# Reordering each engine's work within a batch of a graph attention kernel, with one low part moved from VectorE to GpSimd

**Trace summary.** How to read it: one execution, slowest core, us unless ns; L and a number is a source line. 1 busy time by engine, 2 the same in 40 slices (tenths; PEclk the granted TensorE clock), 3 DMA queues, 4 the chain that set the end, 5 groups by cost and what they waited for, 6 DMA issues and landing times.

```text
span 409.9 us, 8942 instructions; the slowest of 8 cores (407.1 to 409.9 us)
## 1 busy us (share of the span) xinstructions
PE 365.1 (89%) x3519; PEld 293.8 (72%) x3519; DVE 323.0 (79%) x696; ACT 316.4 (77%) x548; POOL 291.5 (71%) x251
## 2 busy tenths in 40 slices
PE   7569787989899898989989898989989898998995
PEld 2238566867788686867868687777868686886894
DVE  3997697969888796969878796988879697977601
ACT  1683969788787988888798878878898888868722
POOL 1842497959688696959878695978869695974621
PEclk9698899999999999999999999999999999999999
DMA  5320010202011020201111030201001010101011
GB/s 130 133 79 0 1 53 2 102 2 86 20 54 51 32 74 1 104 2 54 53 51 54 2 104 0 69 38 53 1 14 40 2 52 2 53 3 51 2 53 53
DMA packets 5370, 17.68 MB, mean 43 GB/s; under 512 B 592, under 2 KB 1104, under 8 KB 5328
## 3 DMA queue, kind: packets, MB, share of 16 engines
q1 hardware_dynamic: 5184, 16.91, 11.7%
q10 hardware_dynamic: 144, 0.20, 0.3%
HBM read 8.72 MB, written 8.39 MB: 42 GB/s over the span
## 4 chain that ended last, share of the span: by engine, by line
DVE 45%; ACT 23%; PE 17%; issue 8%; POOL 3%; DMA 2%; ACTq 0%; DVEq 0%; POOLq 0%
DVE energy L551 23%; ACT prob L806 8%; DVE prob_pair L598 6%; ACT wide L806 5%; ACT prob_pair L818 5%; PE bank_a L411 5%; PE zpsums L353 4%; ACT zt L854 4%; PE energy L321 4%; DVE stat L540 4%; DMA x_sb<-in_x 2%; DVE q_mov L623 2%; DVE q_sta L628 2%; DVE ut_lo L602 2%; DVE nbias_up L556 2%
## 5 line engine op out<-in xcount | busy, mean ns | idle before, releaser
L551 DVE TENSOR_SCALAR_CACHE_REDUCE energy<-energy,nbeta 128x1024 f32<-128x1024 f32 x126 | 161.5, 1284 | 45.4 <-PE energy L321 45.3
L353 PE MATMUL zpsums<-ut,prob 128*128 128x129 f32 x1016 | 142.1, 282 | 0.9 <-POOL ut L996 0.9
L353 PEld LDWEIGHTS zpsums<-ut,prob 128*128 128x128 f32 x1016 | 125.0, 193 | 1.2 <-POOL ut L996 1.1
L1006 POOL TENSOR_TENSOR prob_pair<-wide,prob_pair 128x1024 bf16<-128x1024 f32 x45 | 95.9, 2131 | 2.0 <-ACT prob_pair L818 1.9
L806 ACT ACTIVATE prob<-energy,nbias 128x1024 f32<-128x1024 f32 x63 | 70.2, 1115 | 25.3 <-DVE energy L551 23.7
L349 PE MATMUL zpsums<-ut_hi,prob_pair 128*128 128x129 f16 x476 | 87.7, 222 | 0.7 <-DVE ut_lo L602 0.6
L806 ACT ACTIVATE wide<-energy,nbias_up 128x1024 f32<-128x1024 f32 x60 | 66.8, 1113 | 27.9 <-DVE nbias_up L556 27.9
L351 PE MATMUL zpsums<-ut_hi,prob_pair 128*128 128x129 f16 x476 | 87.8, 220 | 0.0
L350 PE MATMUL zpsums<-ut_lo,prob_pair 128*128 128x129 bf16 x476 | 87.7, 219 | 0.0
L321 PE MATMUL energy<-q_mov,q_sta 128*128 128x512 f16 x252 | 75.3, 381 | 3.5 <-ACT wide L806 1.5
L977 POOL TENSOR_TENSOR hid_lo<-hid,hid_hi 128x512 f16<-128x512 f32 x30 | 34.1, 1157 | 54.4 <-ACT hid_hi L812 54.4
(11 more groups left out here) (159 smaller groups left out, 610.1 us busy)
## 6 DMA issues: line engine op xcount, KB each, us to landing
x_sb<-in_x SPq DMA_DIRECT2D x15, 512.0 KB, 3.4
out_y<-xhy SPq DMA_DIRECT2D x15, 512.0 KB, 2.7
x_sb<-in_x SPq DMA_DIRECT2D x2, 256.0 KB, 5.6
out_y<-xhy SPq DMA_DIRECT2D x1, 256.0 KB, 3.0
out_y<-xhy SPq DMA_DIRECT2D x2, 128.0 KB, 1.9
first_sb<-in_first ACTq DMA_DIRECT2D x1, 192.0 KB, 5.7
more_sb<-in_more SPq DMA_DIRECT2D x1, 131.5 KB, 5.1
```

What stands on the lines that cost most here:

```text
L353: mm = pe.matmul(z, prob_f32(b, n)[:, cols], ut[:, b % 2, n, :], start=(n == 0), stop=(n == T - 1))
L551: lowest = dve.tensor_scalar(e_block(b, k)[:, :], e_block(b, k)[:, :], nbeta[:, :], None, ALU.mult, ALU.min, accum_out=nbias[:, k:k + 1])
L1006: pool.tensor_tensor(prob_lo(b, n), wide[:, n, :], prob_hi(b, n), ALU.subtract).then_inc(pool_lo_done, 1)
```

**Timings so far.**

| what | value |
|---|---|
| time, median of 3 runs | 410.96 us (410.85 to 411.42) |
| the profiled execution's own time | 411.66 us |
| its span, slowest core | 409.9 us (cores 407.1 to 409.9) |
| busy over the span: PE, DVE, ACT, POOL | 365.1, 323.0, 316.4, 291.5 us |
| mean granted TensorE clock, cores | 0.978 to 0.990 |
| chain of work that ended last, by engine | DVE 45%, ACT 23%, PE 17%, issue 8%, POOL 3% |

**Reference program.**

```python
h = maximum(layernorm(x), 0)              # x: (128 batches, C=128, N=1024), float32
# per batch b; wq: (32, C); adj (C, C) serves as wv and as wt
q = wq @ h[b]                             # (32, N)
energy = q.T @ q                          # (N, N)
attn = softmax(energy, axis=-1)
attn = attn / (1e-9 + attn.sum(axis=0, keepdims=True))
x_v = wv @ h[b] + bv[:, None]
x_r = x_v @ attn                          # (C, N)
t = wt @ (h[b] - x_r) + bt[:, None]
t = batch_norm(t)                         # a scale and an offset for each channel
out[b] = x[b] + h[b] + maximum(t, 0)
```

**Patch.** Two things are changed. The low part of block 0's probabilities is made by GpSimd, where it was made by VectorE; the semaphore of VectorE's part goes away and the count of GpSimd's goes from three a batch to four. And within a batch of the loop each of the four engines does its work in another order. The operations, their shapes and their number stay as they were.

```diff
--- before.py
+++ after.py
@@ -201,7 +201,6 @@
         ut_lo_done = sem("ut_lo_done")
         act_hi_done = sem("act_hi_done")
         pool_hi_done = sem("pool_hi_done")
-        dve_lo_done = sem("dve_lo_done")
         pool_lo_done = sem("pool_lo_done")
         limit_ready = sem("limit_ready")
         limit_step = sem("limit_step")
@@ -247,7 +246,7 @@
             return act_hi_done, 3 * (b - 1) + (1, 2, None, 3)[n]
 
         def lo_written(b, n):
-            return (pool_lo_done, 3 * (b - 1) + n) if n else (dve_lo_done, b)
+            return pool_lo_done, 4 * (b - 1) + n + 1
 
         def halves(g):
             return slice(g * HALF, (g + 1) * HALF)
@@ -490,24 +489,30 @@
                     transform(0, 0)
 
             for c in range(2, B):
-                for k in range(T):
-                    energies(c, k)
-                    if k:
-                        attend(c - 1, k - 1)
-                    else:
-                        attend(c - 2, T - 1)
-                    if k == 1:
-                        transform(c - 2, 1)
-                    elif k == 2 and has(c + 1):
-                        project_q(c + 1, 0)
-                    elif k == 3 and has(c + 1):
-                        project_q(c + 1, 1)
-                    elif k == 4:
-                        project_u(c, 0)
-                    elif k == 5:
-                        transform(c - 1, 0)
-                    elif k == 6:
-                        project_u(c, 1)
+                energies(c, 0)
+                energies(c, 1)
+                attend(c - 2, T - 1)
+                attend(c - 1, 0)
+                attend(c - 1, 1)
+                energies(c, 2)
+                if has(c + 1):
+                    project_q(c + 1, 0)
+                energies(c, 3)
+                transform(c - 2, 1)
+                attend(c - 1, 2)
+                energies(c, 4)
+                attend(c - 1, 3)
+                project_u(c, 0)
+                energies(c, 5)
+                if has(c + 1):
+                    project_q(c + 1, 1)
+                attend(c - 1, 4)
+                energies(c, 6)
+                attend(c - 1, 5)
+                energies(c, 7)
+                project_u(c, 1)
+                transform(c - 1, 0)
+                attend(c - 1, 6)
 
 
             attend(LAST - 1, T - 1)
@@ -539,6 +544,12 @@
 
                 dve.bn_stats(stat[:, g, :], x_sb[:, b % SLOTS, halves(g)]).then_inc(stat_step, 1)
 
+            def both_stats(b):
+                dve.wait_ge(stats_done, b)
+                dve.wait_ge(x_in[b % SLOTS], 16 * (b // SLOTS + 1))
+                for g in range(2):
+                    stats(b, g)
+
             def aggregate(b):
                 dve.wait_ge(stat_step, 2 * b + 2)
                 if b:
@@ -592,10 +603,6 @@
                                          u_bank(b, g)[:, :].rearrange("p (t c) -> p t c", c=P), kappa[:, :],
                                          c_scaled[:, None, :].to_broadcast([P, HB, P]),
                                          ALU.mult, ALU.add).then_inc(u_raw_done, 1)
-
-            def low_prob(b, n):
-                dve.wait_ge(*hi_written(b, n))
-                dve.tensor_tensor(prob_lo(b, n), wide[:, n, :], prob_hi(b, n), ALU.subtract).then_inc(dve_lo_done, 1)
 
             def low_ut(b):
                 dve.wait_ge(ut_hi_done, b)
@@ -730,9 +737,7 @@
                 if k in (2, 4, 7):
                     invert_colsum(0, (0, 2, 4)[(2, 4, 7).index(k)])
                 row_max(1, k)
-                if k == 2:
-                    low_prob(1, 0)
-                elif k == 5:
+                if k == 5:
                     split_q(2, 0)
                     invert_rowsum(1, 0)
                 elif k == 6:
@@ -746,30 +751,31 @@
                     add_c(1, 1)
 
             for c in range(2, B):
-                for k in range(T):
-                    if k == 1:
-                        invert_colsum(c - 2, T - 2)
-                    elif k in (3, 5, 7):
-                        invert_colsum(c - 1, k - 3)
-                    if k == 0:
-                        invert_rowsum(c - 1, 1)
-                        low_ut(c - 1)
-                    row_max(c, k)
-                    if k == 2:
-                        low_prob(c, 0)
-                    elif k in (3, 4) and has(c + 1):
-                        split_q(c + 1, k - 3)
-                    elif k == 5:
-                        add_c(c, 0)
-                        invert_rowsum(c, 0)
-                    elif k == 6 and has(c + 2):
-                        dve.wait_ge(x_in[(c + 2) % SLOTS], 16 * ((c + 2) // SLOTS + 1))
-                        for g in range(2):
-                            stats(c + 2, g)
-                    elif k == 7:
-                        if has(c + 2):
-                            aggregate(c + 2)
-                        add_c(c, 1)
+                if has(c + 2):
+                    both_stats(c + 2)
+                invert_rowsum(c - 1, 1)
+                low_ut(c - 1)
+                row_max(c, 0)
+                invert_colsum(c - 2, T - 2)
+                row_max(c, 1)
+                row_max(c, 2)
+                invert_colsum(c - 1, 0)
+                row_max(c, 3)
+                if has(c + 1):
+                    split_q(c + 1, 0)
+                row_max(c, 4)
+                if has(c + 2):
+                    aggregate(c + 2)
+                invert_colsum(c - 1, 2)
+                invert_rowsum(c, 0)
+                add_c(c, 0)
+                row_max(c, 5)
+                if has(c + 1):
+                    split_q(c + 1, 1)
+                row_max(c, 6)
+                invert_colsum(c - 1, 4)
+                row_max(c, 7)
+                add_c(c, 1)
 
 
             invert_rowsum(LAST, 1)
@@ -897,30 +903,33 @@
             high_ut(1)
 
             act.wait_ge(setup_dve, DVE_DONE)
+            relu(0, 0)
             for c in range(2, B):
-                for k in range(T):
-                    if k == 1:
-                        scale_z(c - 2, T - 2)
-                    elif k in (3, 5, 7):
-                        scale_z(c - 1, k - 3)
-                    if k == 0:
-                        if c == 2:
-                            relu(0, 0)
-                        if has(c + 1):
-                            hidden_f32(c + 1)
-                    elif k == 1 and has(c + 1):
-                        hidden_high(c + 1)
-                    elif k == 2:
-                        relu(c - 2, 1)
-                    elif k in (3, 4) and has(c + 1):
-                        high_q(c + 1, k - 3)
-                    elif k == 6:
-                        relu(c - 1, 0)
-                    elif k == 7:
-                        high_ut(c)
-                    softmax(c, k)
-                    if k in (0, 2, 4):
-                        high_prob(c, (0, 1, 3)[k // 2])
+                if has(c + 1):
+                    hidden_f32(c + 1)
+                    hidden_high(c + 1)
+                softmax(c, 0)
+                scale_z(c - 2, T - 2)
+                softmax(c, 1)
+                high_prob(c, 0)
+                if has(c + 1):
+                    high_q(c + 1, 0)
+                softmax(c, 2)
+                relu(c - 2, 1)
+                softmax(c, 3)
+                high_prob(c, 1)
+                scale_z(c - 1, 0)
+                softmax(c, 4)
+                if has(c + 1):
+                    high_q(c + 1, 1)
+                high_prob(c, 3)
+                softmax(c, 5)
+                scale_z(c - 1, 2)
+                high_ut(c)
+                softmax(c, 6)
+                scale_z(c - 1, 4)
+                softmax(c, 7)
+                relu(c - 1, 0)
 
 
             scale_z(LAST - 1, T - 2)
@@ -1044,6 +1053,7 @@
             scale_u(0, 1)
             layer_norm(2)
             low_hidden(2)
+            low_prob(1, 0)
             low_prob(1, 1)
             high_prob(1, 2)
             add_hidden(2)
@@ -1057,16 +1067,16 @@
                 finish(c - 2, 0)
                 if has(c + 1):
                     low_hidden(c + 1)
+                    add_hidden(c + 1)
+                low_prob(c, 0)
                 finish(c - 2, 1)
+                high_prob(c, 2)
                 low_prob(c, 1)
-                high_prob(c, 2)
-                if has(c + 1):
-                    add_hidden(c + 1)
+                scale_u(c, 0)
                 low_prob(c, 2)
-                scale_u(c, 0)
-                low_prob(c, 3)
                 if has(c + 2):
                     layer_norm(c + 2)
+                low_prob(c, 3)
 
             scale_u(LAST, 1)
             finish(LAST - 1, 0)
```

**Estimate beforehand.** Waits between engines bound the 23.48 us batch; afterwards TensorE would, at 21.77. With half a microsecond of new waits, 22.25 a batch saves 1.25 x 14 = 17.5 us: 393 us predicted, range 387 to 403.

**After the run.** The edit saved 6.4% of the run time.

The changed kernel took 384.71 us, the median of 4 runs (384.49 to 386.38), beside 411.19 us for the kernel before (410.85 to 412.13). The ratio is 0.9361, with a 95% interval of 0.933 to 0.9392. The spans of its cores are 380.7 to 383.0 us, and the granted TensorE clock is close to what it was (0.977 to 0.986, before 0.978 to 0.990).

The account below looks back on a forecast made before the run.

Parts of the forecast that it names:

- Nearly all of TensorE's missing 1.7 us is one wait: In each loop batch, the transform's matmuls (line 411) stand 1.6 us for ScalarE's scaled outputs, nearly all of TensorE's missing 1.7.
- the late activation: ScalarE makes the hidden layer's second half late, so GpSimd idles 3.4 us; activations at the batch's head shrink this.
- The low part moved off VectorE: VectorE gives up a low part of 1.93 us a batch and falls to about 17.95 us busy.
- At best 21.77 us a batch: TensorE becomes the loop's bound at its busy time, 1.7 us less a batch, 24 us over 14 batches, giving 387 us.
- Half a microsecond a batch of new waits: With ScalarE and GpSimd within 1 to 2 us of TensorE's bound, some new waits make the loop batch 22.25 us.
- GpSimd at 20.95 us a batch: GpSimd gains a low part of 2.13 us and rises to about 20.95 us busy, still below PE's 21.77.
- The danger that the prediction named: GpSimd delivers late, TensorE's first attend stands over 2 us each batch, about 418 us; chance of slower 0.07.

**Why the prediction named the right waits and gave too little for them.**

**The main cause.** The new order takes away two waits of TensorE that stood one behind the other in each batch, and TensorE then runs without a gap. The first was the transform's wait for ScalarE's scaled outputs; the second, hidden behind it, was project_q's wait for the low part of the hidden layer, which GpSimd could only make after ScalarE's late second activation. In the kernel before (411.3 to 411.5 us, 23.48 us a batch), the first wait taken away alone, by letting the transposes read a constant tile, gave 406.21 us (23.23 a batch), and project_q's last pass then came 1.57 us behind the pass before it, where 0.21 is usual; the second activation made early alone gave 410.48 (23.25); both together gave 386.51 (21.60), against 384.71 (21.33) for the change. The changed order does both: it puts other work of TensorE between an attend and the transform that needs its scaled result, and both activations at the head of ScalarE's batch.

**"Nearly all of TensorE's missing 1.7 us is one wait": right as a reading of the trace, and not as what taking it away is worth.** That wait taken away alone made a batch 0.25 us shorter, because TensorE then stood for the low part of the hidden layer. The prediction had the late activation as a reason for GpSimd to idle, not as TensorE's next wait; that the change moves it too is why the gain came, and in this the forecast had some luck.

**The low part moved off VectorE: listed, and not priced.** The prediction had listed its 1.93 us beside the two waits, without saying what they were worth alone. With the new order and the low part still on VectorE the kernel took 385.85 us; with the old order and only the low part moved, 411.69 beside 411.32, no change. So the order carries the gain. VectorE was 45% of the chain of work that ended last, but its longest wait, 2.3 us a batch, was for energies that TensorE made late. Its busy time fell to 18.32 us a batch, not to about 17.95.

**"At best 21.77 us a batch": wrong, and the first step that failed.** The prediction took TensorE's busy time in a batch of the kernel before, 21.77 of 23.48 us, as the work that would remain; from it came the 387 us at the low end of its range. With no wait left the same matmuls take 21.33 us. Matmuls overlap, and a record runs on past the slot that its matmul costs. TensorE's timeline of the kernel before (start us, us) shows it at the two transforms, in the last pass of the weights and the transposes:

```profile
204.42 0.38 PE L404 MATMUL bank_a<-hid_lo,wt_hi 128*128 128x512 f16 x1
204.63 0.38 PE L405 MATMUL bank_a<-hid_hi,wt_lo 128*128 128x512 f16 x1
206.65 0.66 PE L411 MATMUL bank_a<-first_sb,zt 128*128 128x128 f32 x4 [1.64 <-ACT zt L854]
...
217.81 0.38 PE L405 MATMUL bank_a<-hid_hi,wt_lo 128*128 128x512 f16 x1
218.25 0.66 PE L411 MATMUL bank_a<-first_sb,zt 128*128 128x128 f32 x4
```

A pass of 512 columns is recorded as 0.38 us, yet the next starts 0.21 after it. From the last pass to the transposes it takes 2.02 us at the first place and 0.44 at the second. In the changed kernel, where nothing waits, it takes 0.21 at both:

```profile
220.02 0.38 PE L404 MATMUL bank_a<-hid_hi,wt_lo 128*128 128x512 f16 x1
220.23 0.60 PE L410 MATMUL bank_a<-first_sb,zt 128*128 128x128 f32 x4
...
231.35 0.38 PE L404 MATMUL bank_a<-hid_hi,wt_lo 128*128 128x512 f16 x1
231.56 0.60 PE L410 MATMUL bank_a<-first_sb,zt 128*128 128x128 f32 x4
```

So TensorE lost 2.02 - 0.21 = 1.81 us and 0.44 - 0.21 = 0.23 us, together 2.04 of the 2.15 us by which the batch fell; the record of the wait said 1.64, and nothing at the second place. The waits view of the kernel before did show two places, in the row of the weight loads:

```profile
PEld bank_a L411 <- ACT zt L854: 2.7, 2, 2.1
```

The difference of 21.77 - 21.33 = 0.44 us a batch, or 6 us over 14 batches, is what the prediction did not see.

The Trainium skill says in "Perfetto Trace Analysis", section "Identifying the Most-Contended Engine", that the share of time in which matmuls are busy is no good measure of the distance to the limit, because they are pipelined. The traces agree that it is no good measure: 21.77 us of busy time before and 21.33 after, for the same matmuls.

**"Half a microsecond a batch of new waits": wrong, the second step.** The prediction allowed it because ScalarE and GpSimd would stand within 1 to 2 us of TensorE. In the changed kernel's batch they are busy for 19.41 and 19.89 of 21.33 us and still no wait reaches TensorE. The two steps together are 22.25 - 21.33 = 0.92 us a batch, 12.9 us in all; the first batch of the loop (23.44 us, where it was 24.01) and the stretches before and after the 14 batches (1.7 us longer) gave some of it back, and the time was 8.3 us under the 393 us forecast.

**GpSimd at 20.95 us a batch: too high.** Measured are 19.89. The move costs 2.13 us on GpSimd, but two additions per batch there (`finish`) fell from 1.723 to 1.269 us in the mean, because VectorE's subtraction no longer runs beside one of them; in the old order with the low part moved alone they take 1.27 us as well. The danger that the prediction named, a GpSimd so full that TensorE's first attend stands for it, did not come: GpSimd itself waits 0.8 us for VectorE at the head of the batch.

**What stays open.** The smallest reordering that gives the gain with the full computation was not tried; the two edits of the kernel before removed one wait by data, not by order. Nor was the late second activation put back into the changed kernel. In the changed kernel, with the transforms put back to their old places, the time was 416.67 us, and there TensorE stood for the scaled outputs (1.1 us a batch) and also for the second half of q, whose bank the transform shares (1.2 us).

**What to carry to other kernels.**

On engines that work strictly in order, waits queue behind one another: the first one listed hides those behind it, so removing one may give little and removing two much (here 5.1 and 1.0 us each alone, 25.0 together), and a change is best judged by whether the bound engine is left without any wait. Put work that depends on another engine's late result behind work that does not, on the engine that will be the limit, and let the other engines make early what it needs next. Size a matmul stall by the distance between starts, compared with a place where nothing waits, since the busy time of overlapping matmuls counts part of the stall as work.

**What the runs showed of the hardware that had not been expected.**

A subtraction of two tiles on VectorE and GpSimd's work on two tiles hold each other up when they meet, and in these traces it is the one that starts second that takes longer. In the kernel before, VectorE's low part starts at 209.23 us, while GpSimd is at the low part of the hidden layer (`hid_lo`) until 210.08, and takes 1.93 us; the addition that GpSimd starts at 210.04, while VectorE is still at work, takes 2.25. The timeline of the kernel before:

```profile
207.80 2.28 POOL L977 TENSOR_TENSOR hid_lo<-hid,hid_hi 128x512 f16<-128x512 f32 x2 [3.44 <-ACT hid_hi L812]
...
209.23 1.93 DVE L598 TENSOR_TENSOR prob_pair<-wide,prob_pair 128x1024 bf16<-128x1024 f32 x1
...
210.04 2.25 POOL L1013 TENSOR_TENSOR xhy<-xhy,act_t 128x512 f32<-128x512 f32 x1
```

With the new order and the low part on VectorE, where GpSimd was idle at that moment, the same low part took 1.216 us, and the additions 1.27 each. In the kernel before with the transposes reading a constant tile, VectorE started first and kept its 1.22 us, and GpSimd's two passes took 2.91 us in place of 2.28:

```profile
204.88 1.22 DVE L600 TENSOR_TENSOR prob_pair<-wide,prob_pair 128x1024 bf16<-128x1024 f32 x1
...
205.31 2.91 POOL L979 TENSOR_TENSOR hid_lo<-hid,hid_hi 128x512 f16<-128x512 f32 x2 [3.45 <-ACT hid_hi L814]
```

In these three meetings the second one is longer by 0.71, 0.98 and 0.63 us, and the first had 0.85, 1.12 and 0.79 us left to run. So it looks as if the second waits for most of what is left of the first; no run was made for this alone.

The Trainium skill states in the "GPSIMD Engine Reference", section "1. Specifications", that GpSimd shares its SBUF interfaces with VectorE and that they contend when a VectorE instruction has two SBUF inputs; these numbers agree. So a duration read from a trace is the price in that company, and an operation can be worth less on VectorE, or cost less on GpSimd, than its row says.
